# Second key chunk projected behind the first attention's scores, GpSimd's first low parts behind a bias

**Profiler page.** How to read it: one execution, slowest core, us unless ns; L and a number is a source line. 1 busy time by engine, 2 the same in 40 slices (tenths; PEclk the granted TensorE clock), 3 DMA queues, 4 the chain that set the end, 5 groups by cost and what they waited for, 6 DMA issues and landing times.

```text
span 193.3 us, 5422 instructions
## 1 busy us (share of the span) xinstructions
PE 180.0 (93%) x2240; PEld 117.4 (61%) x2240; DVE 133.7 (69%) x367; ACT 98.1 (51%) x205; POOL 26.2 (14%) x38
## 2 busy tenths in 40 slices
PE   7899999988999899899999999999998999979993
PEld 2456755334567696467777777857677746434372
DVE  1697457867783588899898989798982124755921
ACT  3245116574554463366757575665758732201940
POOL 2160013747525000000000000000000001201000
PEclk9999999999999999999999999999999999999999
DMA  6999999375998977769935379930000000000000
GB/s 206 413 334 290 331 438 429 107 231 198 228 406 272 224 194 201 206 162 414 222 96 172 84 202 380 417 119 3 0 5 3 0 3 0 0 0 3 0 0 7
DMA packets 15287, 33.83 MB, mean 175 GB/s; under 512 B 2064, under 2 KB 8528, under 8 KB 14481
## 3 DMA queue, kind: packets, MB, share of 16 engines
q1 hardware_dynamic: 15120, 33.37, 53.4%
q10 hardware_dynamic: 144, 0.13, 0.3%
HBM read 28.64 MB, written 4.85 MB: 173 GB/s over the span
## 4 chain that ended last, share of the span: by engine, by line
PE 66%; DVE 16%; issue 7%; ACT 6%; POOL 2%; DMA 2%; POOLq 0%; DVEq 0%; ACTq 0%
PE PS L742 12%; PE PS L726 11%; PE PS L697 11%; PE PS L470 4%; PE PS L475 4%; DVE mx L1345 3%; PE PS L528 3%; PE PS L882 2%; DMA first_sb<-first_dram 2%; DVE cols L1125 2%; ACT f L997 2%; PE PS L516 1%; POOL rstd L348 1%; ACT ctxN L1022 1%; PE PS L648 1%
## 5 line engine op out<-in xcount | busy, mean ns | idle before, releaser
L997 ACT ACTIVATE f<-PS 128x512 f32<-128x512 f32 (+1 forms) x104 | 52.3, 576 | 28.5 <-PE PS L726 27.6
L1345 DVE TENSOR_REDUCE mx<-PS 128x1 f32<-128x512 f32 (+1 forms) x104 | 62.5, 653 | 5.5 <-PE PS L697 4.2
L742 PE MATMUL PS<-f,v_ones 128*17 128x128 f32 x784 | 27.5, 274 | 0.1
L742 PEld LDWEIGHTS PS<-f,v_ones 128*17 128x17 f32 x784 | 20.2, 97 | 5.8 <-issue 3.1
L435 PE MATMUL PS<-zeros 128*128 128x512 bf16 x69 | 21.0, 405 | 1.1 <-POOL ones_row L360 1.1
L726 PE MATMUL PS<-q_stacked,k_parts 99*128 99x128 bf16 x196 | 18.9, 219 | 1.0 <-ACT f L997 1.0
L726 PE MATMUL PS<-q_stacked,ctxN 99*128 99x128 bf16 x196 | 19.5, 219 | 0.2 <-ACT f L997 0.2
L348 POOL TENSOR_TENSOR rstd<-vareps,first_sb 64x1 f32<-64x1 f32 x6 | 3.3, 545 | 116.0 <-DVE vareps L415 106.8
L697 PE MATMUL PS<-k_parts,q_stacked 96*128 96x512 bf16 (+1 forms) x52 | 18.8, 370 | 0.0
L697 PE MATMUL PS<-ctxN,q_stacked 96*128 96x512 bf16 (+1 forms) x52 | 18.0, 369 | 0.6 <-DVE mx L1345 0.2
L726 PEld LDWEIGHTS PS<-q_stacked,ctxN 99*128 99x128 bf16 x196 | 13.7, 97 | 6.1 <-issue 2.5
(11 more groups left out here) (290 smaller groups left out, 260.8 us busy)
## 6 DMA issues: line engine op xcount, KB each, us to landing
f<-f_dram SPq DMA_DIRECT2D x2, 2048.0 KB, 14.0
ctxT<-ctx_t_dram SPq DMA_DIRECT2D x5, 512.0 KB, 7.1
ctxN<-ctx_n_dram SPq DMA_DIRECT2D x5, 512.0 KB, 7.3
ctxT<-up_dram SPq DMA_DIRECT2D x2, 1024.0 KB, 7.7
scratch<-down_dram SPq DMA_DIRECT2D x2, 1024.0 KB, 9.4
k_rows<-k_parts SPq DMA_DIRECT2D x3, 640.0 KB, 6.2
k_parts<-k_rows SPq DMA_DIRECT2D x12, 144.0 KB
k_rows<-k_parts SPq DMA_DIRECT2D x3, 512.0 KB, 5.8
```

The source lines that it names most:

```text
L742: mm = pe.matmul(PS[32 * i:32 * i + 17, 6 + hp % 2, 0:128], VX[:, 4 * g + i, hp, :], Pr[:, k % PROB_SLOTS, i * 128:i * 128 + 128], start=( ...
L997: ac.activation(Pr[:, k % PROB_SLOTS, 0:w], PS[:, MAX_BANKS + k % ST_BANKS, 0:w], ACT.Exp).then_inc(ready("probs"), 1)
L1345: ve.tensor_reduce(mx1[:, b, n:n + 1], PS[:, k % MAX_BANKS, 0:w], X, ALU.max).then_inc(ready("part_max"), 1)
```

**Old kernel.**

| | us |
|---|---|
| median of 3 runs | 195.55 (195.34 to 195.84) |
| profiled execution | 195.09 |
| its span | 193.3 |
| TensorE busy | 180.0 (93%) |
| VectorE busy | 133.7 (69%) |
| ScalarE busy | 98.1 (51%) |
| GpSimd busy | 26.2 (14%) |

**Computes.**

```python
# step 1: one head over ctx_1024 (6272 x 128), x is 64 x 128 after a layer norm
Q = jnp.einsum('bsd,kd->bsk', query, Wq_w) + Wq_b
K = jnp.einsum('bsd,kd->bsk', key_, Wk_w) + Wk_b
V = jnp.einsum('bsd,vd->bsv', value, Wv_w) + Wv_b
attn = jax.nn.softmax(jnp.einsum('bqk,bsk->bqs', Q, K) * scale, axis=-1)
return jnp.einsum('bqs,bsv->bqv', attn, V)
...
# step 4: 16 heads over the same context
kv = (key_value_states @ Wkv).reshape(B, K, 2, H, D)
scores = jnp.einsum('bhsd,bhkd->bhsk', q, k) + bias
...
x = x + _L0_xattn_ref(_layernorm(x, axis=-1), ctx_1024, ctx_1024, ...)
x = x + _L0_attn_ref(...)
x = x + _L0_ffn_ref(...)
x = x + _L1_xattn_ref(_layernorm(x, axis=-1), ctx_1024, ...)
x = x + _L1_attn_ref(...)
x = x + _L1_ffn_ref(...)
```

**Patch.** TensorE projects chunk s1 after the last scores instead of ahead of qk0, into bank 7, where the turn of the first probabilities had stood; that turn goes to free columns of bank 0. ScalarE copies its high part between the third and the fourth exponent, and its middle part after the last. VectorE takes its remainder after the overall maximum instead of before the first maximum. GpSimd waits for the first exponent's bias before its first low parts. The rotation of the other units over banks 4 to 6 moves up by one.

```diff
--- before.py
+++ after.py
@@ -86,8 +86,9 @@
 SPLIT_OF = {u: i for i, u in enumerate(u for u, (kind, _) in enumerate(UNITS) if kind != "v")}
 
 OWN_BANK = UNITS.index(("b", 0))
-TURNS = [u for u in range(len(UNITS)) if u != OWN_BANK]
-BANK = {u: 4 + i % 3 for i, u in enumerate(TURNS)} | {OWN_BANK: 3}
+SECOND = SLOT_UNITS["s1"][0]
+TURNS = [u for u in range(len(UNITS)) if u not in (OWN_BANK, SECOND)]
+BANK = {u: 4 + i % 3 for i, u in enumerate(TURNS)} | {OWN_BANK: 3, SECOND: 7}
 EARLIER = dict(zip(TURNS[3:], TURNS))
 
 KEY_PIECES = [(0, 5), (5, 9), (9, len(CHUNKS))]
@@ -362,6 +363,7 @@
             gp.wait_ge(ready("first_in"), 16)
             powers = power()
             next(powers)
+            gp.wait_ge(ready("exp_bias0"), 1)
             low_parts(0, 2)
             gp.memset(BT[0:3 * NEAR_KEYS, 0, 1, :], 0.0).then_inc(ready("near_id"), 1)
             gp.memset(near_id[:, :], 0.0).then_inc(ready("near_id"), 1)
@@ -484,7 +486,6 @@
             fill("s0")
             pe.wait_ge(ready("xnT"), 1)
             pe.matmul(PS[:, 3, 0:T], fi("wqT0"), xnT[:, 0, :], start=True, stop=True).then_inc(ready("q0_ps"), 1)
-            fill("s1")
             pe.wait_ge(ready("q0"), 1)
             pe.matmul(PS[:, 2, 0:T], fi("wk0"), q0T[:, :], start=True, stop=True).then_inc(ready("qk0_ps"), 1)
             for half in range(2):
@@ -495,21 +496,21 @@
             for k in range(7):
                 a, w = (128 + (k - 1) * 512, 512) if k else (0, 128)
                 wait_ctx(pe, a, w)
-                if 4 <= k < 6:
-                    pe.wait_ge(ready("part_rest"), k - 3)
+                if k == 4:
+                    pe.wait_ge(ready("part_rest"), 1)
                 mm = pe.matmul(PS[0:64, k, 0:w], qk0[:, :], CT[:, a:a + w], start=True, stop=True)
                 if k:
                     a = HC + (k - 1) * 512
                     wait_ctx(pe, a, 512)
                     mm = pe.matmul(PS[64:128, k, :], qk0[:, :], CT[:, a:a + 512], start=True, stop=True)
                 mm.then_inc(ready("s0_ps"), 1)
-
+            pe.wait_ge(ready("xnT"), 1)
+            fill("s1")
 
             def turn_probs(k):
                 pe.wait_ge(ready("p0"), k + 1)
                 if k == 0:
-                    pe.wait_ge(ready("xnT"), 1)
-                    mm = pe.transpose(PS[:, 7, 0:64], P0[0:64, 0:128], fi("ident", 64)[:, 0:64])
+                    mm = pe.transpose(PS[:, 0, 128:192], P0[0:64, 0:128], fi("ident", 64)[:, 0:64])
                 else:
                     for i in range(4):
                         a = 128 + (k - 1) * 512 + i * 128
@@ -541,6 +542,7 @@
                 if k == 3:
 
                     pe.wait_ge(ready("m0"), 1)
+                    pe.wait_ge(ready("part_rest"), 2)
                     pe.transpose(PS[0:1, 7, 0:128], col[:, 8:9], ident).then_inc(ready("m0_row_ps"), 1)
                 if k == 5:
                     pe.wait_ge(ready("m0_row"), 2)
@@ -942,15 +944,17 @@
                         ac.activation(part_dst(i, 0), as_part(PS[0:lanes(i, 0), bank, 0:SPLIT_COLS[i][2]], i), ACT.Copy).then_inc(ready("part_high"), 1)
 
 
-            for n in range(2):
-                fill(f"s{n}")
-            middle_parts(2)
+            fill("s0")
+            middle_parts(1)
             for k in range(7):
                 a, w, p = (128 + (k - 1) * 512, 512, 128) if k else (0, 128, 64)
                 g = int(k >= FIRST_STEPS)
+                if k == FIRST_STEPS:
+                    fill("s1")
                 ac.wait_ge(ready("exp_bias0"), g + 1)
                 ac.activation(P0[0:p, a:a + w], PS[0:p, k, 0:w], ACT.Exp, bias=col[0:p, 18 + g:19 + g],
                               scale=float(D) ** -0.5, accum_out=col[0:p, 24 + k:25 + k]).then_inc(ready("p0"), 1)
+            middle_parts(2)
             ac.wait_ge(ready("m0_diff"), 1)
             ac.activation(col[:, 22:24], col[:, 20:22], ACT.Exp, scale=float(D) ** -0.5).then_inc(ready("w0"), 1)
             fill("a0")
@@ -1138,11 +1141,12 @@
                                         op1=ALU.add).then_inc(ready("exp_bias0"), 1)
 
             def keep_turned(k):
-                w, bank = (512, k) if k else (64, 7)
+                w, bank = (512, k) if k else (64, 0)
+                c = slice(0, w) if k else slice(128, 192)
                 ve.wait_ge(ready("pT0_ps"), k + 1)
                 if k >= 3:
                     ve.wait_ge(ready("u0_ps"), k - 2)
-                ve.tensor_copy(PT0[:, k % 3, 0:w], PS[:, bank, 0:w]).then_inc(ready("pT0"), 1)
+                ve.tensor_copy(PT0[:, k % 3, 0:w], PS[:, bank, c]).then_inc(ready("pT0"), 1)
 
             ve.wait_ge(ready("qk0"), 2)
             for k in range(FIRST_STEPS):
```

**Effect.** New time over old: 1.0042, so close to no change.

The changed kernel takes 196.2 us in the median of 18 runs, against 195.38 us for the kernel before, timed beside it 18 times. The ratio is 1.0042, with a 95% interval of 1.0026 to 1.0059, so it is slower by 0.5 to 1.15 us. The profiled execution took 196.64 us, with a span of 194.8 us.

The account below looks back on a forecast made before the run. Between 7.5 and 25.7 us the first attention was taken as a chain across engines, paced by VectorE through the maxima and TensorE from 15.87; 195.55 plus a 0.5 us slip gave 196.05 us, between 195.4 and 196.5.

Parts of the forecast that it names:

- The first gain: On TensorE ahead of the first attention's scores: without the second key chunk before the folded query, scores 0.2 to 0.35 us earlier.
- The quieter VectorE: VectorE up to the maxima: without a 0.65 us remainder, maxima end about 0.6 us earlier; an operation falls from 0.57 to 0.16.
- The price: Between scores and first turn: the chunk takes 0.9 to 1.05 us of TensorE; bias and fourth exponent slip 0.4 to 0.55.
- the slip of the first turn: On TensorE behind the scores: the first turn, at 14.73 us before, moves by -0.3 + 0.9, to about 15.3.
- VectorE's new remainder: On VectorE ahead of the third copy in the first attention: 0.65 us of work that may add 0.1 us.
- The rival: Earlier scores and quieter VectorE close TensorE's gaps between 14.4 and 17.9 us, fourth exponent no later: 195.1 us; no separate chance.

**Why the prediction was right.**

It forecast 196.05 us, 0.5 us over the kernel before; the changed kernel takes 196.2 us against 195.38, a ratio of 1.0042 (1.0026 to 1.0059). The chances were split between no change (0.48) and slower (0.42), because the forecast lay near that line; the interval shows it slower, though its lower end is just below 0.3%, so what came had been given the smaller of the two chances.

**The main cause.** The loss comes from the second key chunk's projection. It was moved on TensorE from a place where TensorE had to wait anyway, while VectorE shaped the query, to a place between the scores and the first turn (the transposition of a step's probabilities), where everything behind it waits. There it takes 1.05 us of TensorE (14.33 to 15.38) and the turn of the probabilities of the fourth of the attention's seven steps comes 0.69 us later. With that projection alone put back, and every other part of the change kept, the kernel took 194.85 us, ratio 0.9986 (0.9963 to 1.001), and the distance from the turn of the normalised rows to the turn of the fourth step's probabilities fell from 12.45 to 11.66 us (11.76 before the change). With the projection done twice there the distance grew by 0.85 us.

**The first gain was sized rightly.** The forecast was that the scores start 0.2 to 0.35 us earlier without the chunk ahead of the query. From the turn of the normalised rows to the last copy ahead of the scores it was 2.84 us before and 2.57 after: 0.27 us.

**The quieter VectorE came, and was worth nothing here.** The forecast was that VectorE, without a remainder to take and without GpSimd beside it, would end its maxima about 0.6 us earlier; they ended at 15.14 us against 15.69. The operation beside the bias fell from 0.57 us to 0.16, as forecast. In the trace before, GpSimd worked from 10.62 to 12.89 us, and the operation, from 12.33 to 12.90, ended with it. After the change GpSimd was idle then. The Trainium skill, GPSIMD Engine Reference, section 1 (Specifications), says that GpSimd shares its SBUF interfaces with VectorE and that they contend when VectorE has two SBUF inputs; by that, the trace agrees for this operation, which adds two columns. But GpSimd's hold, its new wait for the first exponent's bias, is not what did it: with the hold removed the operation still took 0.16 us, because only one low part is left that early, over at 11.46, and the distance to the fourth step's turn was 12.44 us against 12.45. The earlier maxima were then spent waiting: VectorE's copy of the second turn began at 16.28 us, although its last maximum ended at 15.14 (14.45 plus 0.69). With the projection alone put back, where VectorE gets the turns early, the distance was 0.10 us shorter than before (11.66 against 11.76), so the other reorderings may be worth about that much; the measured time does not tell it from nothing.

**The price was the right path, and a little too small.** The forecast was that the chunk, at 0.9 to 1.05 us, would stand ahead of the first turn, hold up VectorE's copy of the second turn and with it the bias and the fourth exponent. It put the first turn at about 15.3, the second copy at 16.2 to 16.3, and the fourth exponent 0.4 to 0.55 us later. Measured were 15.38, 16.28 and 17.64, 0.55 us later. That these agree so closely on the clock is in part luck, because this execution had started 0.13 us earlier. Counted from the turn of the normalised rows the fourth exponent came 0.68 us later (11.61 us against 10.93) and the turn of the fourth step's probabilities 0.69. The term that was too small is the slip of the first turn: the sum took a gain of 0.3 and a chunk of 0.9 us, and the trace shows 0.27 and 1.05. The 0.69 is the 0.27 gained ahead of the scores against 0.96 lost behind their start: from the last copy ahead of the scores to that turn it was 8.92 us before (9.00 to 17.92) and 9.88 after (8.60 to 18.48).

**What of the 0.96 is order and what is work.** The chunk takes 1.05 us, but 0.36 of it falls into time that TensorE had not used before: from the second turn to the first product of turned probabilities with the context it took 0.94 us before (14.93 to 15.87), 0.29 of them idle behind VectorE's copy of the first turn, and 0.58 after (15.59 to 16.17). From there to the fourth turn it took 2.05 us before (to 17.92) and 2.31 after (to 18.48), 0.26 more, which TensorE idled because the fourth exponent was late. With the projection moved behind the second turn, 0.52 us of the 0.96 came back (9.36 us from the last copy ahead of the scores, 9.50 to 18.86), and the kernel took 195.61 us, ratio 1.0001 (0.998 to 1.0022). There VectorE gets the second turn early, the fourth exponent is done at 18.27 us, and TensorE, without a gap, sets the turn at 18.86. Of the 0.52, 0.33 is this wait; 0.18 is that the chunk and the second turn took less from start to start in that order, for a reason that the traces do not show. The other 0.44 us is TensorE's work itself: only 0.51 of the chunk's 0.95 us there found time that TensorE had spent waiting before.

**Terms that did not come.** The forecast allowed 0.1 us for VectorE's new remainder ahead of its third copy; that copy ended at 18.88 us, before TensorE started the product behind the fourth step's turn at 19.06, so it cost nothing. The rival, that the earlier scores close TensorE's gaps and the time falls to 195.1 us, failed although one gap did close: the 0.29 us ahead of the first product went to the chunk, which is longer than the gap, and a gap of 0.26 us opened ahead of the fourth turn, since the exponent it waits for came later, not as early as before.

**What is left over.** The stage accounts for 0.69 us of a measured 0.82, inside its interval of 0.5 to 1.15. The rest is not attributed. In all six profiled executions only three stretches differ by more than 0.1 us: the start, the first attention, and the third residual step, from its normalised rows to the fourth step's, which took between 14.37 and 15.70 us. In that last stretch the granted clock fell to 0.50 in two of the six. Five of the 18 timed executions of the changed kernel have a mean granted clock of 0.991 and took 196.63 to 196.89 us; the other 13 have a median of 195.87, though four of them took 196.41 to 196.95 too. Of the three kernels with the chunk ahead of the turns, ten of 36 executions have a mean of 0.991 or less (5 of 18 as changed, 2 of 12 without GpSimd's hold, 3 of 6 with the chunk twice); of the three with the chunk elsewhere, three of 53 (3 of 29 before the change, none of 12 with the projection put back, none of 12 with it behind the second turn). So such executions come more often with the chunk in that place. This was counted after the fact, and why it should be so is open.

**What to carry to other kernels.**

Before moving filler work off an engine's critical step, look at where that engine idles: TensorE had to wait for the query here, so the chunk ahead of it cost 0.27 us of delay for about 1 us of work. The same chunk behind the scores cost 0.96, of which 0.52 could be had back by letting the two turns, on which another engine waits, go first. A contention that disappears is a gain only if the operation it slowed ends the wait of the next step; here VectorE, done with its maxima earlier, only waited longer.

**What the runs showed of the hardware.**

The granted clock fell to 0.50, the 1.2 GHz level, at 52 to 54 us of the changed kernel's profiled execution, where 16 matmuls took 0.936 us each in the median against 0.592 at 1.00. TensorE had been as busy ahead of it as in the trace before, where the clock stayed at 1.00: 5.37 of 6 us against 5.36 between 44 and 50 us, and 1.81 of 2 against 1.80 between 50 and 52. What made it fall is left open. It also fell to 0.50 in the profiled execution with the projection done twice, at 54 to 56 us. The same stretch was uneven at the full clock as well: with GpSimd's hold alone removed TensorE stood still in it for 0.94 us ahead of a group of 64 matmuls.

The warm-up matmuls at the start took a different time from execution to execution: the same 14 took 4.59 us before (from 1.14) and 5.87 with the projection behind the second turn (from 1.13). There TensorE came to the normalised rows at 6.93 us though they were ready at 6.28; in the kernel before it waited for them, and began at 6.16. The Trainium skill, TensorE: Matmul & The Clock Gate, Part 1, says that the number of slow matmuls at a kernel's start varies from run to run; by that, the traces agree as far as the start of the work varies, though the granted clock that they show is 1.00 in both. So a stage is better compared from its first step on the engine in question than from the start of the span.
